# Reordering both ends of a fused block's attention part: text batches, mixing copies, weight rounding, last chunk and first gate tile

## What was changed

At the front, the third and fourth batches of text statistics become one chunk longer and begin one later, the order of statistics, means and variances on VectorE changes, one of the four first pairs of mixing inputs (`v` = 1) is made by VectorE instead of ScalarE (`mixed`), and GpSimd's multiplication of the rounded gate weight by its steps stands before the first two mixings. At the end of the attention part, a warm-up has 9 matmuls instead of 12, VectorE normalises one of the two sequences of the last chunk, and that chunk's transposes and copy stand behind the work on the maximum. The first gate tile is turned into parts in two halves, with a wait before each half's first use in the product. GpSimd's rounding of the two later weights waits for the parts of the first two tiles instead of for the step size.

```diff
 SEGW = B * (NIMG + 1)
 PAIRW = 2 * (NTXT + 1)
 LN1_LOADS = ((0, 2), (2, 6), (6, NCH))
-LN1_BATCHES = ((0, 2), (2, 6), (6, 9), (9, 12), (12, NCH))
-
-WARM = (8, 8, 6, 7, 12)
+LN1_BATCHES = ((0, 2), (2, 6), (6, 10), (10, 13), (13, NCH))
+
+WARM = (8, 8, 6, 7, 12, 9)
 EXP_CLAMP = 1.1420073898156842e26
 QMAX = 32767.0
 WMAX = 7.0
...
                 if n:
                     pool.wait_ge(S["wdeq"], n)
                 nc.gpsimd.tensor_scalar(wint, raw_ffn[n], WMAX, -WMAX - 1.0, ALU.min, ALU.max).then_inc(S["wint"], 1)
+                pool.wait_ge(S["wint"], 2 * n + 1)
+                nc.gpsimd.tensor_copy(raw_ffn[n], wint).then_inc(S["wint"], 1)
             def weight_products(n):
                 wb = raw_ffn[n].rearrange("p (k b) -> p k b", b=BLK)
-                pool.wait_ge(S["wint"], 2 * n + 1)
-                nc.gpsimd.tensor_copy(raw_ffn[n], wint).then_inc(S["wint"], 1)
                 pool.wait_ge(S["wint"], 2 * n + 2)
                 pool.wait_ge(S["wscale"], n + 1)
                 nc.gpsimd.tensor_tensor(wb, wb, by_block(bmax, n), ALU.mult).then_inc(S["wdeq"], 1)
...
             rsqrt_txt(0)
             weight_integers(0)
             rsqrt(1, 0, PX, ("ve_img", "rs_img"), 1)
+            weight_products(0)
             mix(0)
             mix(1)
             rsqrt_txt(1)
-            weight_products(0)
             clamp(0)
             mix(2)
             mix(3)
...
                     rsqrt_out(v - 3)
                 if v + 4 < NV:
                     mix(v + 4)
-                if v in (0, 3, 7):
-                    rsqrt_txt({0: 2, 3: 3, 7: 4}[v])
+                if v in (0, 3, 6):
+                    rsqrt_txt({0: 2, 3: 3, 6: 4}[v])
             for c in range(NV - 3, NALL):
                 rsqrt_out(c)
-            pool.wait_ge(S["x_scale"], 1)
+            pool.wait_ge(S["xl"], 3)
             for n in range(1, 3):
                 weight_integers(n)
                 weight_products(n)
...
             pe.wait_ge(S["exp_k"], NV)
             warm_up(WARM[4], ident, K_BANK)
             t2(NV - 5)
-            warm_up(WARM[4], ident, K_BANK)
+            warm_up(WARM[5], ident, K_BANK)
             wo(NV - 2)
             pe.wait_ge(S["ax_ready"], NV)
             wo(NV - 1)
-            for c in range(NV - 4, NALL):
+            for c in range(NV - 4, NALL - 1):
                 t2(c)
...
                     freed(j, m)
                     for ih in range(CH):
                         for k, (a, b) in enumerate(PAIRS):
+                            if done is S["g_psum"] and m == 0 and not later(j) and k < 2:
+                                pe.wait_ge(S["xl" if k else "xh"], ih + 1)
                             last = nc.tensor.matmul(PSUM[:, m, :], wT[a][:, ih, m * P:(m + 1) * P],
                                                     xq[:, bass.ds(j, 1), 2 * b:2 * b + 2, ih, :].rearrange("p j r t -> p (j r) t"),
                                                     start=(ih == 0 and k == 0), stop=(ih == CH - 1 and k == len(PAIRS) - 1))
...
                     pe.wait_ge(S["g_sb"], M * j - M + m + 1)
             def gate_step(j):
-                pe.wait_ge(S["xh"], j + 1)
-                pe.wait_ge(S["xl"], j + 1)
+                if later(j):
+                    pe.wait_ge(S["xh"], j + 2)
+                    pe.wait_ge(S["xl"], j + 2)
                 product(j, wgT, S["g_psum"], gate_free)
             pe.wait_ge(S["h2_ready"], NALL)
...
             nc.tensor.transpose(PSUM[0:3, O_BANK, 0:P], amax[:, 0:3], ident[:]).then_inc(S["xrow"], 1)
             pe.wait_ge(S["xdiag"], 1)
             nc.tensor.matmul(PSUM[:, O_BANK, P:P + 3], ones[:], xdiag[:], start=True, stop=True).then_inc(S["xall"], 1)
+            t2(NALL - 1)
             warm_up(WARM[2], ident, DECAY_BANK)
             pe.wait_ge(S["xq_ready"], NALL)
             loop(pe, NF, gate_step)
...
                     act.wait_ge(S["prep_t"], n + 1)
                     nc.scalar.copy(JOBS[n][1][0], bank_view(n)).then_inc(S["prep_hi"], 1)
-            def normalise(dst, src, k, first_col, s_out):
-
-                for s in range(SEQS):
+            def normalise(dst, src, k, first_col, s_out, count=SEQS):
+
+                for s in range(count):
                     c = bass.ds(first_col + s, 1)
                     nc.scalar.activation(dst[:, s * C:(s + 1) * C], src(s), ACT.Identity, bias=nm[k][:, c],
                                          scale=rs[k][:, c]).then_inc(s_out, 1)
...
                     act.wait_ge(S["t2"], c - 1)
                     act.wait_ge(S["x2_max"], c - 1)
                 act.wait_ge(S["nm"], c + 1)
-                normalise(x2[c % 2], lambda s: h2[c % 4][:, s * C:(s + 1) * C], 2 + c % 2, 0, S["x2_ready"])
+                normalise(x2[c % 2], lambda s: h2[c % 4][:, s * C:(s + 1) * C], 2 + c % 2, 0, S["x2_ready"],
+                          1 if c == NALL - 1 else SEQS)
             def a5(c):
...
             a1(0)
             a1(1)
             a2(0)
-            a2(1)
             a3k(0)
             a1(4)
             a1(5)
...
             a4(NV - 2)
             a4(NV - 1)
             a5(NV - 2)
-            a5(NV - 1)
             act.wait_ge(S["x_scale"], 1)
-            act.wait_ge(S["xq_ready"], NALL)
             def x_integers(j, p):
                 if not (isinstance(j, int) and j < 2):
-                    act.wait_ge(S["xl"], j - 1)
+                    act.wait_ge(S["xl"], j)
                 nc.scalar.activation(xint[p], XQ[:, bass.ds(j * 4 * C, 4 * C)], ACT.Copy, scale=col("x_recip")).then_inc(S["xi"], 1)
-            x_integers(0, 0)
+            act.wait_ge(S["xq_ready"], NALL - 1)
+            for h in range(CH):
+                halves = [t.rearrange("p (r h t) -> p h r t", r=2, h=CH)[:, h] for t in (xint[0], XQ[:, 0:4 * C])]
+                nc.scalar.activation(*halves, ACT.Copy, scale=col("x_recip")).then_inc(S["xi"], 1)
+            a5(NV - 1)
+            act.wait_ge(S["xq_ready"], NALL)
             x_integers(1, 1)
...
                     dve.wait_ge(S["pn"], v + 1)
                     nc.vector.tensor_copy(seeds[:, 1, v, :], segments(Pn[v], v)[:, :, NIMG]).then_inc(S["seed_n"], 1)
                     dve.wait_ge(S["seed_n"], v + 1)
+
+            def mixed(v):
+
+                h, g = v % CH, v // CH
+                dve.wait_ge(S["t1"], turned(v) + 1)
+                dve.wait_ge(S["omt_ready"], 1)
+                src, a, x = PSUM[:, t_bank(v), :], tokens(am[v % 4], v), plain(xm[g % 3][h], v)
+                src = src.rearrange("p (x s y) -> p x s y", x=PX, y=PX)
+                a, x = (t.rearrange("p s (y x) -> p x s y", x=PX) for t in (a, x))
+                dve.wait_ge(S["am_ready"], turned(v))
+                nc.vector.tensor_scalar(a, src, omt[:, h:h + 1], None, ALU.mult).then_inc(S["am_ready"], 1)
+                dve.wait_ge(S["ax_ready"], turned(v))
+                nc.vector.tensor_scalar(x, src, chan[:, 2, h:h + 1], None, ALU.mult).then_inc(S["ax_ready"], 1)
             def s3r(v):
                 dve.wait_ge(S["den"], v + 1)
...
             dve.wait_ge(S["wall"], 1)
             weight_unit(0, PSUM[:, O_BANK, P:P + 1])
             dve.wait_ge(S["txt_in1"], 16)
-            text(*LN1_BATCHES[1])
+            text(LN1_BATCHES[1][0], LN1_BATCHES[1][0] + 2)
+            mixed(1)
+            text(LN1_BATCHES[1][0] + 2, LN1_BATCHES[1][1])
             text_variance(1)
             weight_steps(2)
-            text_means(1)
+            nc.vector.tensor_copy(amax[:, 1:3], wloc[:, 1:3])
             dve.wait_ge(S["txt_in2"], 16)
             text(*LN1_BATCHES[2])
             text_variance(2)
+            text_means(1)
             for v in range(NV):
                 s3d(v)
+                if v == 2:
+                    weight_low(0, NLATE - 1)
+                if v == 4:
+                    weight_low(NLATE - 1, NLATE)
                 if v >= 5:
                     s4b(v - 5)
                 if v >= 4:
                     s4n(v - 4)
                 if v >= 3:
                     s4a(v - 3)
-                if v in (1, 4, 8):
-                    text_means({1: 2, 4: 3, 8: 4}[v])
                 for k in (3, 4):
                     n = LN1_BATCHES[3][0] + v
                     if LN1_BATCHES[k][0] <= n < LN1_BATCHES[k][1]:
                         text(n, n + 1)
                         if n == LN1_BATCHES[k][1] - 1:
                             text_variance(k)
+                if v in (1, 4, 7):
+                    text_means({1: 2, 4: 3, 7: 4}[v])
                 s3n(v)
-                if v == 1:
-                    weight_low(0, NLATE - 1)
-                if v == 3:
-                    weight_low(NLATE - 1, NLATE)
                 s3r(v)
             s4n(NV - 4)
             s4a(NV - 3)
...
             s4n(NV - 2)
             s4b(NV - 3)
             s4n(NV - 1)
+            dve.wait_ge(S["nm"], NV)
+            dve.wait_ge(S["t2"], NALL - 2)
+            dve.wait_ge(S["x2_ready"], SEQS * (NALL - 1))
```

(16 more changed lines are left out.)

## The program it belongs to

```python
h = concat([patches(x) @ W.T + b + pos_emb, txt], axis=1)      # (32, 144, 256)
h = h + attention(layernorm(h))
h = h + ffn(layernorm(h))

def attention(x):
    xs = shift(x, 1)                                # the token before
    xm = x * time_mix + xs * (1 - time_mix)
    k = exp(minimum(xm @ Wk.T, 60)); v = xm @ Wv.T; r = xm @ Wr.T
    # wkv(y): first * y_t + S_(t-1),  S_t = decay * S_(t-1) + y_t
    return (sigmoid(r) * (wkv(k * v) / (wkv(k) + 1e-16))) @ Wo.T

def act_qdq(x):                                     # one step size for the whole tensor
    s = maximum(max(abs(x)) / 32767, 1e-12)
    return clip(round(x / s), -32768, 32767) * s

def ffn(x):                                         # weights: 4 bits, a step for each 32 inputs
    x = act_qdq(x)
    up = act_qdq(x @ dequant(w_up).T); gate = act_qdq(x @ dequant(w_gate).T)
    gate = act_qdq(gate * round16(sigmoid(gate)))
    return act_qdq(gate * up) @ dequant(w_down).T
```

## Where the time went without the edit

| what | value |
|---|---|
| time, median of 3 runs (lowest, highest) | 534.57 us (533.65, 534.79) |
| profiled execution: its own time, its span | 539.11 us, 537.3 us |
| mean granted TensorE clock | 0.951 |
| busy share: PE, DVE, ACT, POOL | 90%, 84%, 62%, 32% |
| DVE busy of 20 us, from 20, 40, 60, 80 us on | 15.69, 17.29, 17.75, 19.40 |
| PE busy of 20 us, from 20, 40, 60, 80 us on | 13.72, 13.25, 16.44, 19.10 |
| granted clock of 20 us from 220 us on | 0.66 |

### Profiler output for the unedited kernel

The page is one execution under the profiler, slowest core; times in us unless marked ns, Lnnn a source line. Parts: engine busy times, 40 slices in busy tenths (PEclk is TensorE's granted clock), DMA queues, the critical chain, the costliest instruction groups (busy, mean ns, idle before and its releaser), DMA issues.

```text
span 537.3 us, 7326 instructions
## 1 busy us (share of the span) xinstructions
PE 483.5 (90%) x2364; PEld 291.4 (54%) x2364; DVE 453.9 (84%) x627; ACT 334.8 (62%) x440; POOL 172.0 (32%) x185
## 2 busy tenths in 40 slices
PE   8688399799999997689999899999989895999997
PEld 7554265465656557534444444444434342788886
DVE  2878989999999999499999989999979989555552
ACT  2454566586877554536555699998598876533430
POOL 0478587789898765184000000000000000000000
PEclk9889699999999999779999989999999898799999
DMA  8900010001011010100000000000000001134433
GB/s 327 422 1 0 1 41 20 20 20 41 20 40 40 21 39 20 41 1 0 0 0 0 2 0 0 0 1 0 1 0 0 0 0 39 40 119 139 134 123 112
DMA packets 11874, 24.49 MB, mean 46 GB/s; under 512 B 1221, under 2 KB 5957, under 8 KB 11466
## 3 DMA queue, kind: packets, MB, share of 16 engines
q1 hardware_dynamic: 11552, 24.12, 12.5%
q10 hardware_dynamic: 298, 0.09, 0.1%
HBM read 14.77 MB, written 9.44 MB: 45 GB/s over the span
## 4 chain that ended last, share of the span: by engine, by line
PE 34%; DVE 22%; ACT 4%; issue 2%; POOL 0%; DVEq 0%; ACTq 0%
PE PSUM L634 18%; PE PSUM L710 13%; DVE gmax L1314 6%; DVE BIG L1324 5%; DVE gmax L1286 2%; DVE gmax L1281 2%; ACT WORK L986 1%; DVE WORK L1331 1%; ACT WORK L990 1%; PE PSUM L565 1%; DVE gmax L1388 1%; PE PSUM L546 1%; PE PSUM L558 1%; DVE BIG L1148 1%; DVE BIG L1383 1%
## 5 line engine op out<-in xcount | busy, mean ns | idle before, releaser
L634 PE MATMUL PSUM<-XQ,WT 128*128 (+1 forms) x936 | 208.0, 385 | 10.8 <-ACT WORK L990 4.6
L634 PEld LDWEIGHTS PSUM<-XQ,WT 128*128 128x128 f16 x936 | 92.2, 99 | 126.2 <-issue 13.5
L516 PE MATMUL PSUM<-BIG 128*128 128x512 f32 x216 | 98.3, 593 | 3.1 <-POOL BIG L405 1.8
L710 PE MATMUL PSUM<-WT,XQ 128*128 128x256 f16 x648 | 72.2, 275 | 0.0
L710 PEld LDWEIGHTS PSUM<-WT,XQ 128*128 128x128 f16 x648 | 64.0, 99 | 8.1 <-issue 0.2
L469 POOL PARTITION_ALL_REDUCE tot<-amax x3 | 1.1, 360 | 202.6 <-DVE amax L1234 202.6
L516 PEld LDWEIGHTS PSUM<-BIG 128*128 128x128 f32 x216 | 39.6, 190 | 40.7 <-issue 37.8
L1148 DVE RECIPROCAL BIG<-BIG 128x512 f32<-128x512 f32 x18 | 60.0, 3331 | 0.0
L900 ACT COPY BIG<-PSUM 128x512 f32 (+1 forms) x54 | 31.6, 585 | 36.8 <-PE PSUM L634 36.8
L546 PE MATMUL PSUM<-BIG 128*128 128x256 f32 x144 | 41.0, 410 | 10.0 <-POOL BIG L432 9.9
L1015 ACT ACTIVATE WORK<-BIG,sc 128x1536 int16 (+1 forms) x17 | 26.8, 1575 | 34.1 <-DVE XQ L1425 34.0
(11 more groups left out here) (141 smaller groups left out, 751.5 us busy)
## 6 DMA issues: line engine op xcount, KB each, us to landing
h_scratch<-WORK SPq DMA_DIRECT2D x18, 256.0 KB, 2.0
XQ<-h_scratch SPq DMA_DIRECT2D x18, 256.0 KB, 2.7
out<-WORK SPq DMA_DIRECT2D x16, 256.0 KB, 2.2
XQ<-in_txt SPq DMA_DIRECT2D x1, 2560.0 KB, 22.8
BIG<-in_tokx SPq DMA_DIRECT2D x3, 768.0 KB, 6.5
BIG<-in_proj SPq DMA_DIRECT2D x1, 1024.0 KB, 14.5
XQ<-in_txt SPq DMA_DIRECT2D x1, 1024.0 KB, 16.2
BIG<-in_wg SPq DMA_DIRECT2D x1, 768.0 KB, 10.0
```

What stands on the lines that cost most here:

```text
L516: last = nc.tensor.matmul(PSUM[:, bank, :], projT[n][:, ih, oh * P:(oh + 1) * P], x[ih], start=(ih == 0), stop=(ih == CH - 1))
L634: last = nc.tensor.matmul(PSUM[:, m, :], wT[a][:, ih, m * P:(m + 1) * P], xq[:, bass.ds(j, 1), 2 * b:2 * b + 2, ih, :].rearrange("p j r t ...
L710: last = nc.tensor.matmul(PSUM[:, p, s * C:(s + 1) * C], op[p][b][:, m, s * P:(s + 1) * P], wdT[a][:, m, :], start=(m == 0 and k == 0), st ...
```

## Measured

Change in run time: -0.86%.

| | before | after |
|---|---|---|
| time, median (lowest, highest) | 534.90 us (533.64, 539.43), 11 runs | 531.04 us (529.94, 532.68), 11 runs |
| profiled execution: its own time, its span | 539.11 us, 537.3 us | 532.35 us, 530.5 us |
| mean granted TensorE clock | 0.951 | 0.956 |
| busy share: PE, DVE, ACT, POOL | 90%, 84%, 62%, 32% | 91%, 85%, 63%, 32% |

The kernel is faster: ratio 0.9914, 95% interval 0.9885 to 0.9943, which is 4.6 us of the mean of the runs; the medians lie 3.9 us apart. The two spans differ by 6.8 us, as the first profiled execution of before was one of its slower ones (539.11 us for a median of 534.90), so the spans alone overstate the gain.

A forecast was written before the change was run, and what follows sets the result against it. VectorE was taken to bound the attention part, then a serial chain, then TensorE and VectorE nearly level in the gate stage. Gains of 2.3 + 0.6 + 0.8 + 2.6 = 6.3 us gave 528.3 us, range 525.5 to 531.8.

The forecast's parts named there:

- VectorE sets the pace of the attention part: Attention part: the vector engine was taken to set the pace, before the feed-forward part starts on a serial chain.
- 2.3 us for the front: Start of the attention part: first scan near 38.0 for 39.15, one more text chunk done, some later idle time gone.
- some of the later idle time: Attention part after the first scan: part of the idle time was to go too, inside the front's 2.3 us.
- 0.6 us for a shorter warm-up: End of the attention part: second warm-up (24 passes, 2.84 us) outlasts its successor's possible start; three quarters save 0.6 us.
- 0.8 for the last transposes moved behind the maximum: End of the attention part: last transposes (1.09 us) stood ahead of the maximum's transpose; behind it they save 0.8 us.
- GpSimd's rounding made the first casts slow: Gate stage start: first cast 1.93 us beside rounding, 0.34 alone; gate product about 2 us after the scale, not 5.
- the gate stage goes by VectorE, which gains less than TensorE: Gate stage: TensorE gains about 4 us, VectorE only about 3, and the stage goes by the slower.
- the 2.6 us for the start of the gate stage: Gate stage start: 2.6 us gained beyond 1.4 us already counted above or lost to the warm-up.
- this collision: Gate stage: postponed rounding starts 3 us later and meets the scale arithmetic and third tile's cast; VectorE gains about 3.
- None should be given back: After the changed parts: the whole 6.3 us lies upstream of unchanged work, so none of it should be lost.

## Looking back

### Why the time fell by 4.6 us, and why that was near the forecast

The main cause is the front, the reordered start of the attention part: with its edits alone the kernel took 531.2 us for 535.3 (ratio 0.9911), as little as with the whole change (531.0 us, ratio 0.9914). The edits from the end of the attention part on add nothing to that in the total. Against the kernel with the front's edits alone, the profile after is 2.9 us shorter from the last reciprocal to the gate stage's first maximum on VectorE (35.5 us for 38.4) and as much longer behind it: 2.0 us in the up stage, where TensorE's clock fell, and 0.9 us in the rest. (The up stage is here VectorE's work from the total of the gate product's maxima to that of the up product's.) Alone, these edits made the kernel slower, 538.5 us; its up stage of 81.5 us for 79.7 and 80.8 in two profiles of before is a part of that, and the rest stays open.

1. **That VectorE sets the pace of the attention part, and that its waits are what an order can remove: right.** From 30 to 200 us VectorE waited 7.8 us for other engines, and after the change 0.6 us. The 18 reciprocals, one in each step, span 157.6 us for 162.9 and 163.6 in two profiles of before.

2. **2.3 us for the front: the term that was mis-sized most.** It came to 5.3 to 6.0 us between the first and the last reciprocal. The sum counted one wait, 2.73 us for a square root, and took off it about 1.4 us for two copies and 1.4 for a wait; these cost 1.94 and 1.85 us. It had the first scan near 38.0 us, and it began at 38.67 (39.15 and 37.80 in two profiles of before), so the gain lies behind it. The sum named "some of the later idle time" without looking for it: 2.7 us at the low parts of the gate weight, asked for one step before they were ready, and 1.8 us for later square roots. With only VectorE's order changed, the reciprocals span 158.8 us; the 2.7 us saved ahead of the first scan come back there as a wait of 3.5 us for GpSimd's clamp, and the earlier weight products and mixing remove that. By time, that kernel was not clearly faster (ratio 0.9978, interval 0.9950 to 1.0007), so the share of each part in the timed gain is open.

3. **0.6 us for a shorter warm-up and 0.8 for the last transposes moved behind the maximum: right at an equal clock, not seen in the profile after.** The warm-up's 18 passes took 3.49 us there, for 24 in 2.84 before: TensorE's granted clock was 0.50 of full from 205 to 207 us, and 1.00 in both profiles of before. With the same code the warm-up took 2.17 us at a clock of 1.00 in the kernel whose rounding is released early. From the last reciprocal to the transposed maxima the old code took 17.3 us where the clock held and 19.0 and 18.9 where it fell (24 passes in 4.41 and 3.94 us, with the front's edits alone and with VectorE's order alone), the new code 16.2 and 17.5 us. So these two edits, with VectorE normalising half of the last chunk, gave 1.1 to 1.4 us at an equal clock, and a clock that fell in the warm-up took 1.3 to 1.6. Why it fell in that warm-up in four of the six changed kernels' profiles, and in neither of before, is open.

4. **That GpSimd's rounding made the first casts slow: right, with its number.** With the rounding released early in the changed kernel, a half cast took 1.60 us for 0.29, and the gate stage's first maximum started 19.7 us behind the transposed maxima for 18.0. In the profile after, the rounding spares the first two tiles and hits the steps of the later weights and the third tile. VectorE's rows, then GpSimd's of the same time:

```profile
225.80 2.22 DVE L1063 TENSOR_SCALAR bmax<-bmax,wfac 128x48 f32<-128x48 f32 x1
...
231.44 2.77 DVE L1291 CAST XQ<-WORK 128x1024 int16 x1 [0.36 <-DVE sc L1308]
...
234.36 3.03 DVE L1293 TENSOR_TENSOR XQ<-WORK,XQ 128x1024 int16 x1 [0.16 <-DVE XQ L1291]
...
243.95 0.41 DVE L1291 CAST XQ<-WORK 128x1024 int16 x1
```

```profile
225.20 2.77 POOL L370 TENSOR_TENSOR WT<-WT,brec 128x1536 f32<-128x1536 f32 x1 [8.77 <-DVE XQ L1293]
...
231.14 2.78 POOL L382 TENSOR_TENSOR WT<-WT,bmax 128x1536 f32<-128x1536 f32 x1
233.88 2.96 POOL L370 TENSOR_TENSOR WT<-WT,brec 128x1536 f32<-128x1536 f32 x1
```

   The first row took 0.25 us at its quickest in the kernel before; here it ends at 228.02, just behind the GpSimd instruction that began at 225.20 and ended at 227.97. The cast takes 2.77 us beside GpSimd and 0.41 alone. The Trainium skill, page "SBUF — State Buffer", section "SBUF: two separate sides", calls the port pair that VectorE and GpSimd share an exclusive lock: whichever starts first of a GpSimd instruction and a VectorE one of certain kinds has it for the whole instruction, and the other stands still. The ends of these rows agree with that: the cast ends at 234.21 and the subtraction at 237.39, 0.3 and 0.6 us behind the GpSimd instructions that began before them (233.92 and 236.84).

5. **That the gate stage goes by VectorE, which gains less than TensorE: right in kind, too large in size.** The step mis-sized here is the 2.6 us for the start of the gate stage. From the last reciprocal to its first maximum VectorE gained 1.3 us, where the sum had 4.0 in all (0.6, 0.8 and 2.6). Behind the transposed maxima it reached the third tile's cast 4.1 us sooner than before (12.1 us for 16.2), and then lost 2.6 of them in the two instructions of that tile, which stand straight ahead of the first maximum. Before, they read:

```profile
241.75 1.46 DVE L1265 CAST XQ<-WORK 128x1024 int16 x1 [0.36 <-DVE sc L1276]
243.36 1.71 DVE L1267 TENSOR_TENSOR XQ<-WORK,XQ 128x1024 int16 x1 [0.16 <-DVE XQ L1265]
```

   After, they took 2.77 and 3.03 us. The forecast named this collision and took too little off for it. TensorE began the gate product 3.0 us behind the scale, where 2 was forecast, straight behind the warm-up that stands ahead of it. It gained 2.15 us from the transposed maxima to its first gate matmul, and about 0.8 more from the clock: the granted clock was 1.00 from 225 us on, 1 us behind the first matmul, and 0.50 for 2.7 us behind it before, so the first copy of the product came 2.1 us behind the first matmul for 2.85. From its first maximum to the gate stage's total VectorE took exactly as long as before, 61.9 us in all eight profiles.

6. **"None should be given back": wrong, and the step that matters.** Behind the transposed maxima TensorE gained about 3 us and VectorE, which sets the length of the gate stage, 1.45. TensorE ended its transposes behind the gate product at 297.10 us, 2.1 ahead of VectorE's total at 299.23 (0.55 and 0.1 ahead before), and had to wait for VectorE, 4.15 us idle for 2.57 and 2.14 before. Granted clock of TensorE after (start and end, busy us and instructions, clock, DMA share, GB/s), then with the front's edits alone:

```profile
295.00:300.00 5.00, 2.11 (x20) 1.00 0.02 5
300.00:305.00 5.00, 3.74 (x9) 0.50 0.00 0
305.00:310.00 5.00, 5.00 (x20) 0.82 0.00 0
310.00:315.00 5.00, 5.00 (x25) 1.00 0.00 0
```

```profile
300.00:305.00 5.00, 2.70 (x18) 1.00 0.00 2
305.00:310.00 5.00, 5.00 (x24) 1.00 0.00 0
```

   In that idle time the clock fell to 0.50 of full, 1.2 GHz for 2.4, and stayed there from 300 to nearly 307 us; VectorE waited 2.58 us for the first up products (1.6 and none before), and the up stage is 81.7 us long. In the eight profiles it is 79.7 us behind 1.38, 2.14, 2.19, 2.21 and 2.46 us of idle time, 80.8 us behind 2.57 (there the clock fell about 1 us into the up product), 81.7 us behind 4.15 and 81.5 us behind 4.34. With 14 matmuls of a warm-up put into that gap of the changed kernel, the clock stayed at 1.00, the up stage took 79.7 us and the kernel 526.9 us for 531.0; 2.0 of these 4.1 us are the up stage's. The Trainium skill, page "TensorE: Matmul & The Clock Gate", section "Part 1: The HAM clock gate", says that "the default state is throttled, and activity releases the throttle". The trace agrees: the clock was at 0.50 at the end of the idle time, and rose once the up product was under way.

7. **The total.** 6.3 us were forecast and 4.6 measured, and the 531.0 us lay inside the range of 525.5 to 531.8 near its slow end. That is in part luck, because two errors had opposite signs: 3.0 to 3.7 us too little for the front, and 3.7 to 4.7 us too much for what lies behind it (2.7 us of gain that did not come, and 1.0 to 2.0 us lost in the up stage).

### What to carry to other kernels

When one engine sets the pace of a pipelined loop, list every wait of that engine in the whole loop with its releaser, not only those next to the edit: work that is asked for a step before it is ready is cheap to move. Before a gain of the engine that is not the bottleneck is welcomed, look at where that engine next waits; if it is TensorE, a longer wait can cost more than was won, and matmuls that compute nothing can be worth their place there. Take a second profile of the kernel before, and compare stretches between landmarks, not absolute times.

### What was not expected of the hardware

- The level of TensorE's clock decided more than any edit behind the front: after 4.15 us of idle time the next stage was 2.0 us longer than after 2.2 us, and after 2.57 us, in the one profile that has it, 1.0 us longer.
- The same warm-up behind the same 2.75 us of idle time took 2.17 us or 3.49 us in two kernels whose code up to it is the same. The clock's level there (0.50 of full from 205 to 207 us in one, 1.00 throughout in the other) is not fixed by the program's order alone.
- Unchanged code gave times from 533.4 to 539.2 us over 25 runs, a spread larger than the change, while the kernel with the added warm-up stayed within 526.1 to 527.4 over 6.
